# Border rows, expert weights and a grid sum reordered ahead of the first batch of a stencil-and-adapter kernel

**Trace summary.** The page is one execution under the profiler, slowest core; times in us unless marked ns, Lnnn a source line. Parts: engine busy times, 40 slices in busy tenths (PEclk is TensorE's granted clock), DMA queues, the critical chain, the costliest instruction groups (busy, mean ns, idle before and its releaser), DMA issues.

```text
span 710.4 us, 13846 instructions
## 1 busy us (share of the span) xinstructions
PE 660.1 (93%) x4401; PEld 516.4 (73%) x4401; DVE 585.4 (82%) x789; ACT 575.3 (81%) x1069; POOL 523.1 (74%) x557
## 2 busy tenths in 40 slices
PE   2258899999999999999999999999999999999994
PEld 1126587778887778778888778877888777877782
DVE  5857389888888889888888888988888888988855
ACT  4545689888888888988888888988888888898754
POOL 1507388777887788877887778887788778887731
PEclk9989899999999999999999999999999999999998
DMA  8986123322333332332333332332233332233022
GB/s 317 240 249 216 63 57 123 134 97 99 131 133 133 133 108 99 133 126 81 118 133 133 133 132 88 120 133 100 98 127 133 133 133 113 100 127 132 28 110 89
DMA packets 29154, 90.29 MB, mean 127 GB/s; under 512 B 7721, under 2 KB 8272, under 8 KB 24400
## 3 DMA queue, kind: packets, MB, share of 16 engines
q1 hardware_dynamic: 28848, 89.55, 35.9%
q10 hardware_dynamic: 288, 0.52, 0.4%
HBM read 51.74 MB, written 38.31 MB: 127 GB/s over the span
## 4 chain that ended last, share of the span: by engine, by line
PE 89%; DMA 4%; SPq 3%; ACT 2%; POOL 1%; issue 0%; DVE 0%; POOLq 0%; DVEq 0%; ACTq 0%
PE x_ps L539 47%; PE x_ps L583 16%; PE y_ps L573 15%; PE y_ps L575 8%; PE x_ps L548 2%; DMA comb_dram<-staged 2%; PE y_ps L514 1%; DMA c_yp<-in_L_cond_B_grid_dram 1%; DMA dts<-in_condB_dt_dram 1%; SPq L196 1%; SPq L199 1%; POOL c_c L281 1%; ACT spent L436 0%; ACT staged L407 0%; ACT u L370 0%
## 5 line engine op out<-in xcount | busy, mean ns | idle before, releaser
L316 POOL TENSOR_TENSOR D<-Z 128x1020 f32<-128x1020 f32 x64 | 120.7, 1886 | 81.1 <-DVE Z L729 81.1
L320 POOL TENSOR_TENSOR C<-f,W 128x1024 f32<-128x1024 f32 x64 | 153.6, 2400 | 0.0
L322 POOL TENSOR_TENSOR Yp<-u,c_yp 128x1024 f32<-128x1024 f32 x64 | 152.3, 2380 | 0.0
L729 DVE TENSOR_TENSOR Z<-u_ps,c_z 128x1024 f32<-128x1024 f32 x64 | 78.1, 1221 | 76.1 <-ACT u_ps L378 76.0
L573 PE MATMUL y_ps<-comb,hT 128*128 128x512 f32 x256 | 131.1, 594 | 0.8 <-ACT hT L480 0.8
L456 ACT ACTIVATE xT<-x_ps 128x512 f32<-128x512 f32 x128 | 76.2, 596 | 63.9 <-PE x_ps L539 63.9
L583 PE MATMUL x_ps<-xT,downT 128*128 128x512 f32 x256 | 117.5, 603 | 4.8 <-ACT xT L456 4.8
L575 PEld LDWEIGHTS y_ps<-wide,xbT 128*128 128x128 f32 x512 | 64.1, 140 | 67.4 <-issue 67.4
L774 DVE SCALAR_TENSOR_TENSOR y_ps<-y_ps,neg_mean,gamma 128x512 f32<-128x512 f32 x128 | 90.2, 751 | 6.8 <-ACT spent L436 6.8
L788 DVE SCALAR_TENSOR_TENSOR g<-y_ps,rstd,beta 128x512 f32<-128x512 f32 x128 | 89.7, 743 | 2.5 <-POOL rstd L332 2.5
L436 ACT ACTIVATE spent<-y_ps,neg_mean 128x512 f32<-128x512 f32 x128 | 86.8, 684 | 2.1
(11 more groups left out here) (100 smaller groups left out, 1237.7 us busy)
## 6 DMA issues: line engine op xcount, KB each, us to landing
f<-in_x_dram SPq DMA_DIRECT2D x32, 1024.0 KB, 4.7
out_dram<-g SPq DMA_DIRECT2D x64, 512.0 KB, 3.0
comb<-comb_dram SPq DMA_DIRECT2D x32, 258.0 KB, 2.7
comb_dram<-staged SPq DMA_DIRECT2D x18, 258.0 KB, 2.7
c_xp<-in_L_cond_B_grid_dram SPq DMA_DIRECT2D x1, 1024.0 KB, 4.8
c_xm<-in_L_cond_A_grid_dram SPq DMA_DIRECT2D x1, 1024.0 KB, 6.9
c_yp<-in_L_cond_B_grid_dram SPq DMA_DIRECT2D x1, 1024.0 KB, 8.9
c_ym<-in_L_cond_A_grid_dram SPq DMA_DIRECT2D x1, 1024.0 KB, 10.9
```

The lines of the kernel that those rows point to most:

```text
L316: pool.tensor_tensor(out=D[:, h, :, dlo:dlo + n], in0=Z[:, :, zlo + 2:zlo + 2 + n], in1=Z[:, :, zlo:zlo + n], op=ALU.subtract).then_inc(s[ ...
L320: pool.tensor_tensor(out=C[:, h, :, :], in0=f[:, k, :, J], in1=W[:, :, :], op=ALU.mult).then_inc(s["c_done"], 1)
L322: pool.tensor_tensor(out=Yp[:, h, :, 0:n], in0=u[:, k, :, lo:lo + n], in1=c_yp[:, :, lo:lo + n], op=ALU.mult).then_inc(s["y_done"], 1)
```

**Starting point.**

- median of 3 runs: 712.26 us (710.0 to 713.43)
- profiled execution: 712.2 us, span 710.4 us
- TensorE busy: 660.1 us (93%)
- VectorE, ScalarE, GpSimd busy: 585.4, 575.3, 523.1 us
- share of TensorE in the chain that ended last: 89%
- mean granted clock: 0.986

**Computes.**

```python
Af, Bf = A_grid[None] * f[:, None], B_grid[None] * f[:, None]      # f: (32, 512, 512)
gradv = _grad(Af[:, 0], 1) + _grad(Af[:, 1], 2)
gradvv = _grad2(Bf[:, 0], 1) + _grad2(Bf[:, 1], 2) + _grad(_grad(Bf[:, 2], 2), 1) + _grad(_grad(Bf[:, 2], 1), 2)
x = maximum(f + (-gradv + gradvv * 0.5) * dt[:, None, None], 0)
hidden = gelu(x @ down_W.T + down_b)                               # (32, 512, 128)
hidden = hidden @ expert_W[idx].T + expert_b[idx] + domain_emb[idx]
y = hidden @ up_W.T + up_b + x
out = (y - mean(y)) * rsqrt(var(y) + 1e-5) * ln_gamma + ln_beta
```

**Patch.** The border rows and the second batch's grid are issued right behind the coefficient grids; the two zero rows come after them. The expert weights go from ScalarE's queue into the second `u` tile, which is free until batch 1, instead of the tile of the halved grid. The sum of the two halved grids is taken by VectorE, between its two pairs of coefficient operations, and no longer by GpSimd.

```diff
-        expert = halfX.rearrange("p n j d -> p (n j d)").rearrange("p (e a) -> p e a", e=E)
+        expert = u[:, 1, :, :].rearrange("p t d -> p (t d)").rearrange("p (e a) -> p e a", e=E)
...
             sp.dma_start(c_z[:, :, :], grid_v[1][2]).then_inc(grid_in["B2"], 16)
 
-            sp.wait_ge(s["coef_ready"], 2)
-            sp.wait_ge(s["zeroed"], 3)
-            sp.dma_start(c_xp[0:1, 0, :], ghosts[0:1, :]).then_inc(s["ends_zeroed"], 16)
-            sp.dma_start(c_xm[P - 1:P, T - 1, :], ghosts[0:1, :]).then_inc(s["ends_zeroed"], 16)
-
-            sp.wait_ge(s["sum_ready"], 1)
-            sp.dma_start(expert, expert_W.rearrange("e p a -> p e a")).then_inc(s["expert_in"], 16)
             for m in range(2):
...
             sp.dma_start(dts[:, 1:2], dt_b[1:2].partition_broadcast(P)).then_inc(f_in[1], 16)
 
+            sp.wait_ge(s["coef_ready"], 2)
+            sp.wait_ge(s["zeroed"], 3)
+            sp.dma_start(c_xp[0:1, 0, :], ghosts[0:1, :]).then_inc(s["ends_zeroed"], 16)
+            sp.dma_start(c_xm[P - 1:P, T - 1, :], ghosts[0:1, :]).then_inc(s["ends_zeroed"], 16)
+
...
-            pool.wait_ge(s["half_ready"], 2)
-            pool.tensor_tensor(out=c_c[:, :, :], in0=halfX.rearrange("p a b d -> p (a b) d"), in1=halfY.rearrange("p a b d -> p (a b) d"),
-                               op=ALU.add).then_inc(s["sum_ready"], 1)
...
             act.activation(flat(halfX), c_xp[:, :, :].rearrange("p t d -> p (t d)"), ACT.Copy, scale=0.5).then_inc(s["half_ready"], 1)
+            act.dma_start(expert, expert_W.rearrange("e p a -> p e a")).then_inc(s["expert_in"], 16)
             act.wait_ge(grid_in["B1"], 16)
...
             grids(c_xp, c_xm, halfX, 0)
-
+            dve.wait_ge(s["half_ready"], 2)
+            dve.tensor_tensor(out=c_c[:, :, :], in0=halfX.rearrange("p a b d -> p (a b) d"), in1=halfY.rearrange("p a b d -> p (a b) d"),
+                              op=ALU.add).then_inc(s["sum_ready"], 1)
```

**Outcome.** Change in run time: +0.76%.

| | before | after |
|---|---|---|
| median of 10 runs each | 711.44 us | 716.95 us |
| ratio to before, 95% interval | | 1.0076 (1.0055 to 1.0097) |
| profiled execution, span | | 717.4 us, 715.6 us |
| first table matmul of the second group, TensorE | 47.39 us | 52.84 us |
| first stencil matmul, TensorE | 56.53 us | 61.75 us |

The account below looks back on a forecast made before the run. TensorE is busy from 80 us, so only the first batch's start, held by late border loads, counts. A 4.3 us gain, between 1.3 us (transfer time alone) and the 4.85 us stall, gave 708.0 us, range 704.0 to 711.5.

Parts of the forecast that it names:

- Removing SyncE's waits, the one for the coefficients among them, wins time.: SyncE's queue: waits for the coefficients, for the sum and behind the expert weights go; whole gain taken as 4.3 us.
- VectorE has 9.23 us of idle time that absorbs late arrivals.: VectorE, idle until 43.34 us for border data: 9.23 us of slack absorbs the first grids arriving a few us late.
- The later table matmuls start when the first table store returns.: TensorE before the first stencil: 9.32 us of table matmuls follow the first store, predicted to move from 46.54 to about 42 us.
- The border data arrive at about 39 us, since they are issued earlier.: Border loads in SyncE's queue: issued ahead, their data come at about 39 us; gain taken as 4.3 us.
- the case of transfer time alone: DMA from 10 to 22 us: if only transfer time counts, its unused 0.11 of 12 us, about 1.3 us, is won.
- the full stall of 4.85 us: SyncE at the first border load: if loads also run more densely, the gain grows to this stall and a little more.
- The weights' packets delay the first grids by a few us, within the slack: DMA loads at the start: weights brought forward delay the first grids a few us, absorbed by VectorE's 9.23 us idle time.
- the strongest way to slower: Weights' packets delay first batch's grid and z grid beyond 9.23 us, ScalarE's table starts late: 715 us; slower by over 0.5%: 0.08.
- The sum costs VectorE about 2.3 us and frees 4.48 us.: VectorE's coefficient work: sum costs about 2.3 us against 4.48 us stood beside GpSimd; about 2 us free, off the path.

**Why the prediction was wrong.**

The main cause: the change put two zero rows of 2 KB each behind the border rows and a 1 MB grid in SyncE's queue, and VectorE's second product of the first batch, `U`, waits for both. The last of them was issued at 29.34 us and landed at 44.87 us, and VectorE stood 10.99 us for it. With only these two transfers moved behind that grid in the kernel before, the time rose from 711.79 us, the median of 22 runs beside these, to 716.7 us (ratio 1.0089, interval 1.0060 to 1.0118). In the changed kernel with only these two transfers issued from ScalarE's queue instead, at about 17 us, it was 710.17 us (0.9979, interval 0.9954 to 1.0005), and with them put back ahead of the border rows 710.75 us (0.9984, interval 0.9961 to 1.0006).

- *Removing SyncE's waits, the one for the coefficients among them, wins time.* This is the step that failed. That wait guarded the zero rows; moving it back moved them as well. The prediction counted the wait that SyncE lost and put the later zero rows at nothing: it never asked when they would land or who needs them. They cost the kernel before 4.9 us when they alone were moved.
- *VectorE has 9.23 us of idle time that absorbs late arrivals.* The prediction said this of the grids that the weights delay, not of the zero rows, and for the zero rows it doesn't hold. The idle time lay behind the first half's products, ahead of the ghost rows (the border rows of all grids, computed once). The zero rows hold a product ahead of it, with four large operations and 5 us still to do when they land. Ghost work could start at 49.81 us instead of 43.34 us.
- *The later table matmuls start when the first table store returns.* True before (46.64 us on ScalarE). After the change ScalarE also had its second half to do first, which waited until 49.93 us for VectorE. So the later tables started at 52.84 us instead of 47.39 us. That is 5.45 us, close to the 5.5 us by which the medians differ. The ghost rows came 6.5 us later, but part of that was hidden: in the kernel before they were ready 1.6 us ahead of the first stencil, after the change 0.4 us ahead of it.
- *The border data arrive at about 39 us, since they are issued earlier.* Wrong as well. In the changed kernel the last border load was issued 13.7 us earlier and landed at 42.1 us, against 43.34 us before. With the zero rows issued from ScalarE's queue VectorE started on the border data at 43.32 us, and with them put back in front at 44.44 us, though there no border load stood longer than 1.4 us at its issue, against 4.85 us before. The prediction had named the case of transfer time alone, with a gain of 1.3 us, and then took 4.3 us, between it and the full stall of 4.85 us. The measured gain of the change with the zero rows issued from ScalarE's queue, 1.6 us with an interval that includes zero, is near that case. DMA was busy 0.96 to 1.05 from 10 to 40 us after the change; that its work is the bound is argued from this and from the nearly unmoved arrival, and no run with fewer bytes was made.
- *The weights' packets delay the first grids by a few us, within the slack; the strongest way to slower is that they exceed it.* The first half held: the first batch's grid was used 3.3 us later and the z grid landed 7.4 us later, and with the weights in ScalarE's queue and the zero rows early the kernel lost nothing (710.17 and 710.75 us against 711.79). The time did end on the slower side, near the 715 us named, but by another way, so that this number came near is luck.
- *The sum costs VectorE about 2.3 us and frees 4.48 us.* Right: the sum took 2.28 us, and the first edge product 0.16 us, where before it stood 4.48 us beside GpSimd's sum of 5.12 us. The Trainium skill, "SBUF — State Buffer", section "SBUF: two separate sides", says that GpSimd and VectorE, in some forms of VectorE's operations, lock a shared port pair for a whole instruction and that the loser blocks; this case's two traces agree, with 4.48 us beside GpSimd's sum and 0.16 us without it. The gain lies off the path: VectorE finished its four coefficient grids at 25.5 us instead of 27.5 us, and then waited 6.59 us for the z grid.

**What to carry to other kernels.**

When a wait is moved in an issuing queue, follow the transfers behind it, however small: look up when they land in their new place and what the consumer still has to do after them. Idle time on an engine is slack only for arrivals that are needed at or behind that point of its program. And where the DMA engines are full, as here with a busy share of 0.96 to 1.05, earlier issue alone brings little: 13.7 us earlier at the issue were 1.3 us at the landing. Put what is needed first in front, and issue a tiny transfer before the megabytes and not behind them; from which of two queues made no difference here (710.17 and 710.75 us).

**What the runs showed of the hardware.**

A 2 KB zero row, issued behind 3.3 MB of border rows and grid (16 loads of 128 KB, 4 of 64 KB, one of 1,024 KB), landed 15.5 us after its issue; in the kernel before, issued behind the five coefficient grids and the first batch's grid, it took 5.7 us. But what stands ahead of it in its own queue is not all: with the weights in ScalarE's queue the two zero rows took 9.3 and 14.5 us from SyncE's queue ahead of the border rows, and 10.0 and 15.1 us from ScalarE's. In both cases they were issued at about 17 us and had landed at 32.1 and 32.3 us, before `U` wanted them. So beside the weights the second of these rows took 14.5 to 15.5 us from either queue and in either place; what made it late for `U` after the change was its issue at 29.34 us instead of about 17 us.

The weights, in ScalarE's queue from 10.27 us on, took 20.2 us to land, against 10.2 us in SyncE's queue later. The Trainium skill, "DMA: Bandwidth & Descriptors", section "Issuing engines are not separate DMA queues", says that transfers from all engines run on the same 16 DMA engines and interleave. The traces agree: beside the weights the z grid, in SyncE's queue, took 22.9 us to land, and 23.8 us where the border rows behind it were issued only from 18.2 us on, against 15.5 us before. Issuing itself can stand too: 3.94 us for one zero row after the change, 4.85 us for one border load before it, with no wait on another engine shown; most border loads took 0.42 us.
